# Row maxima one sequence ahead in the first steps of a fused attention and routed-expert kernel, two ahead from step 3

**Profiler page.** How to read it: one execution, slowest core, us unless ns; L and a number is a source line. 1 busy time by engine, 2 the same in 40 slices (tenths; PEclk the granted TensorE clock), 3 DMA queues, 4 the chain that set the end, 5 groups by cost and what they waited for, 6 DMA issues and landing times.

```text
span 313.5 us, 13099 instructions
## 1 busy us (share of the span) xinstructions
PE 288.7 (92%) x5323; PEld 219.8 (70%) x5323; DVE 220.0 (70%) x539; ACT 209.2 (67%) x383; POOL 118.8 (38%) x139
## 2 busy tenths in 40 slices
PE   8799987969787999999999999999999999998983
PEld 3456545846565788878888888888888887874651
DVE  4685995589996576676757666675866667686953
ACT  2424075554568778777877878777777877577871
POOL 3334054012047546364463626445363322211600
PEclk9999998999999999999999999999999999998998
DMA  7698499481315242232314232231423223018431
GB/s 199 176 238 183 109 278 251 138 226 43 91 33 140 59 117 58 72 91 66 88 56 116 56 103 71 61 86 52 122 54 83 71 57 84 20 59 234 136 109 33
DMA packets 46666, 33.88 MB, mean 108 GB/s; under 512 B 5032, under 2 KB 43944, under 8 KB 46480
## 3 DMA queue, kind: packets, MB, share of 16 engines
q1 hardware_dynamic: 42448, 26.83, 32.2%
q0 software_dynamic: 2496, 5.12, 6.1%
q10 hardware_dynamic: 1664, 1.10, 1.4%
HBM read 13.17 MB, written 6.75 MB: 64 GB/s over the span
## 4 chain that ended last, share of the span: by engine, by line
PE 67%; DVE 15%; ACT 5%; issue 5%; DMA 4%; POOL 2%; SPq 0%; ACTq 0%; DVEq 0%
PE bank L1323 13%; PE bank L1331 11%; PE bank L1273 11%; PE bank L1222 10%; DVE row_max L774 4%; PE bank L1230 3%; PE bank L1136 3%; PE bank L1143 3%; PE bank L1307 3%; ACT probs L711 2%; DVE w_slots L938 2%; PE bank L1293 2%; PE bank L1315 2%; PE bank L1152 2%; PE bank L1129 1%
## 5 line engine op out<-in xcount | busy, mean ns | idle before, releaser
L774 DVE TENSOR_REDUCE row_max<-bank 128x2 f32<-128x512 f32 (+3 forms) x176 | 106.3, 636 | 23.9 <-PE bank L1210 20.0
L711 ACT ACTIVATE probs<-bank 128x512 f32<-128x512 f32 (+1 forms) x176 | 90.1, 557 | 30.8 <-PE bank L1230 30.0
L1222 PE MATMUL bank<-qk_stack 64*64 64x64 bf16 (+3 forms) x1024 | 61.3, 236 | 9.1 <-DVE row_max L774 4.2
L527 POOL DMA_INDIRECT expert_rows<-y_slot,token_of x39 | 38.6, 991 | 65.3 <-DVE y_slot L1012 54.8
L1202 PE MATMUL bank<-qk_stack 64*64 64x64 bf16 (+3 forms) x1024 | 61.4, 236 | 0.9 <-DMA qk_stack<-parts 0.9
L1222 PEld LDWEIGHTS bank<-qk_stack 64*64 64x64 bf16 x1024 | 34.3, 107 | 25.4 <-issue 11.7
L687 ACT ACTIVATE w_slots<-w_all 128x1156 f32 x39 | 45.5, 1167 | 4.9 <-issue 2.2
L1006 DVE TENSOR_TENSOR hT<-bank,w_slots 128x512 f32<-128x512 f32 x39 | 27.0, 692 | 31.0 <-PE bank L1323 31.0
L1273 PE MATMUL bank<-probs,v_diag 128*32 128x64 f32 (+3 forms) x1024 | 46.9, 311 | 1.0 <-issue 0.8
L513 POOL DMA_INDIRECT xs_slot<-normalised_rows,from_row x39 | 38.1, 976 | 23.3 <-PE bank L1230 12.1
L1323 PE MATMUL bank<-xsT_slot,w_slots 128*128 128x128 f32 x312 | 44.3, 285 | 0.0
(11 more groups left out here) (132 smaller groups left out, 373.3 us busy)
## 6 DMA issues: line engine op xcount, KB each, us to landing
qk_stack<-parts SPq DMA_DIRECT2D x120, 64.0 KB, 2.0
qk_stack<-parts SPq DMA_DIRECT2D x32, 128.0 KB
w_all<-w_experts SPq DMA_DIRECT2D x8, 512.0 KB, 5.7
normalised_rows<-xn_all SPq DMA_DIRECT2D x4, 512.0 KB, 7.7
xn_all<-expert_rows SPq DMA_DIRECT2D x8, 256.0 KB, 4.5
out<-xn_all SPq DMA_DIRECT2D x7, 256.0 KB, 2.7
x_all<-x SPq DMA_DIRECT2D x3, 512.0 KB, 7.7
xs_slot<-normalised_rows,from_row POOLq DMA_INDIRECT x39, 2.6
```

The lines of the kernel that those rows point to most:

```text
L527: pool.indirect_dma_start(y_dram[:, :], bass.IndirectOffsetOnAxis(token_of[:, t:t + 1], axis=0), y_slot[:, t % 3, :], None).then_inc(S[f"y ...
L711: act.activation(probs[:, m % PROBS, 0:w], bank[:, 0:w], ACT.Exp).then_inc(emptied, 1)
L774: dve.tensor_reduce(row_max[b % 2][:, n, pairs[0]:pairs[-1] + 1], bank[:, 0:ln_u * len(pairs)].rearrange("p (c k) -> p c k", k=ln_u), AX.X ...
L1222: pe.matmul(bank[rows, c * ln_u:(c + 1) * ln_u], k[rows, p, kb * BLK:(kb + 1) * BLK], q[rows, p, kb * BLK:], start=(c == 0), stop=False, s ...
```

**Old kernel.**

| what | value |
|---|---|
| median of 3 runs | 320.81 us (317.63 to 322.53) |
| profiled execution | 315.59 us |
| its span | 313.5 us |
| TensorE matmul (PE) | 288.7 us, 92% |
| TensorE weight load (PEld) | 219.8 us, 70% |
| VectorE (DVE) | 220.0 us, 70% |
| ScalarE (ACT) | 209.2 us, 67% |
| GpSimd (POOL) | 118.8 us, 38% |
| chain that ended last | PE 67%, DVE 15%, ACT 5%, issue 5%, DMA 4% |

**Computes.**

```python
xn = layernorm(x)                                   # (16, 256, 128)
q, k, v = (xn @ W.T + xn @ B.T @ A.T * 2 for each)  # 16 heads of 8
s = q k^T / sqrt(8) + slope_h * (i - j), causal
attn = (softmax(s) v) @ Wp.T
e = argmax(xn @ Wr + br)                            # one of 8 experts per token
ffn = relu(xn @ W1[e] + b1[e]) @ W2[e] + b2[e]      # 128 -> 512 -> 128
out = x + attn * silu(ffn)
```

**Patch.** The maxima of sequence 1 leave the stretch ahead of the loop. Steps 0, 1 and 2 take the maxima of sequences 1, 2 and 3 (`partner`), those of sequence 4 stand alone at the ends of steps 2 and 3 (`LONE_MAX`), and from step 3 on they are two ahead as before. The eleven units stand in places 0 to 3 of a step (3, 3, 3, 2), places 4 and 5 have none, and the products with v (`values`) are all in their own step. The routed tiles begin one place later and stand in other places. Ahead of the loop the moments of tiles 16 to 23 come from sums and sums of squares by ScalarE, and VectorE takes those of tiles 24 to 31 in one run; the projection of sequence 3, two transposes and all logits follow the maxima of sequence 0. The input and experts are loaded in another order.

```diff
-GROUPS = ((0, 1), (2, 3), (4, 5), (6, 7), (8, 9), (10,))
+GROUPS = ((0, 1, 2), (3, 4, 5), (6, 7, 8), (9, 10), (), ())
 NG = len(GROUPS)
-BURSTS = ((0, 1, 2, 3), (4, 5, 6, 7), (8, 9, 10))
+LAST_MAX = 3
+BURSTS = GROUPS[0:4]
 NPV = len(BURSTS)
 BURST_OF = {u: n for n, units in enumerate(BURSTS) for u in units}
-BURST_AT = {2: (0, 0), 4: (0, 1), 0: (1, 2)}
+BURST_AT = {1: 0, 2: 1, 3: 2, 4: 3}
 PROBS = 8
 
 
 AHEAD = 4
-TURN_O, PROJECT, TURN_MAX, TURN_BACK, VALUES_OF, OUT = 1, 1, 2, 3, 3, 4
-
-
-ROWS_TURN = 3 * NG + 1
-TILE_OFFSETS = (1, 2, 4, 5)
+TURN_O, VALUES_OF, TURN_BACK, PROJECT, OUT, KEEP_O = 0, 4, 4, 4, 5, 5
+
+
+CLOSE = 3
+LONE_MAX = {(CLOSE - 1, 5): (0, 1, 2, 3), (CLOSE, 4): (4, 5, 6, 7), (CLOSE, 5): (8, 9, 10)}
+PARTS_AT = {(i, LAST_MAX): i + 1 for i in range(CLOSE)} | {(CLOSE, 5): CLOSE + 1} | {(i, 0): i + 1 for i in range(CLOSE + 1, NB - 1)}
+TURN_MAX_AT = {(i, 4): i + 1 for i in range(CLOSE)} | {(CLOSE, 5): CLOSE + 1} | {(i, 2): i + 1 for i in range(CLOSE + 1, NB - 1)}
+LOAD_MAX_AT = {(i, 5): i + 1 for i in range(CLOSE + 1)} | {(i, 3): i + 1 for i in range(CLOSE + 1, NB - 1)}
+
+
+def partner(i):
+    return i + 1 if i < CLOSE else i + 2
+
+
+
+ROWS_TURN = 3 * NG + 2
+TILE_OFFSETS = (2, 3, 5, 6)
 TURNS = [ROWS_TURN + t // 4 * NG + TILE_OFFSETS[t % 4] for t in range(SLOT_TILES + 1)]
 PLACES = [divmod(g, NG) for g in TURNS]
 TILES_AT = {place: (t,) for t, place in enumerate(PLACES)}
...
-EXPERT_AT = {(0, g): g for g in range(NG)} | {(1, 1): 6, (1, 2): 7}
+EXPERT_AT = {(0, 0): (0, 1), (0, 1): (2,), (0, 2): (3,), (0, 3): (4,), (0, 4): (5,), (1, 1): (6,), (1, 2): (7,)}
...
-CROW_AT = (1, 4)
-CROW_SPREAD_AT = (1, 5)
-FIRST_WEIGHTS_AT = (2, 5)
...
-XT_AT = {(0, g): (g + 3,) for g in range(2, 6)}
-LOGITS_AT = {divmod(g + 1, NG): ms for (_, g), ms in XT_AT.items()}
-CHOOSE_AT, COUNT_AT, RANK_AT, SLOTS_AT = (1, 0), (1, 1), (1, 2), (1, 3)
+CROW_AT = (2, 4)
+CROW_SPREAD_AT = (2, 5)
...
+FIRST_WEIGHTS_AT = (3, 2)
...
+XT_AT = {(0, 3): (5,), (0, 4): (6, 7), (0, 5): (8,)}
+LOGITS_AT = {divmod(i * NG + g + 1, NG): ms for (i, g), ms in XT_AT.items()}
+CHOOSE_AT, COUNT_AT, RANK_AT, SEGMENTS_AT, SLOTS_AT = (1, 0), (1, 1), (1, 2), (1, 3), (1, 4)
...
-IDS_AT, TILE_EXPERTS_AT = (2, 3), (2, 4)
-PROJECT_FIRST = {6: 2, 8: 3}
-TURN_FIRST = {(0, 4): 2, (0, 7): 3, (0, 9): 4}
-LOGITS_FIRST = {(0, 3): 0, (0, 5): 1, (0, 7): 2, (0, 9): 3, (1, 0): 4}
-MOMENTS_FIRST = {(0, u): 13 + u for u in range(3, NU)} | {(1, u): 24 + u for u in range(8)}
-MAX_FIRST = (1, 2)
+IDS_AT, TILE_EXPERTS_AT = (2, 4), (2, 3)
+BETWEEN_AT = (SEGMENTS_AT, TILE_EXPERTS_AT)
+PROJECT_FIRST = {8: 2}
+TURN_FIRST = {5: 2}
+XT_LATE = (3, 4)
+SQUARED = range(16, 24)
+MOMENTS_LATE = range(24, NT)
...
                 if b == 0:
                     load_x(3, 16, 24)
+                    load_x(4, 24, 32)
                     load_const_rows(sp, 1, 1, 2)
                 if b == 1:
-                    load_x(4, 24, 32)
                     load_const_rows(sp, 2, 2, STACKS)
-            load_max_rows(0)
+                if b == 2:
+                    load_max_rows(0)
...
-                    if g == TURN_MAX + 1:
-                        if i + 1 < NB:
-                            load_max_rows(i + 1)
-                    if i > 0 and g == TURN_MAX + 2 and i + 3 < NB:
-                        store_q(sp, i + 3, 2)
-                        store_k(sp, i + 3, 2)
+                        store_both(i + 3, g)
+                        store_q(sp, i + 3, g)
+                        store_k(sp, i + 3, g)
+                    if (i, g) in LOAD_MAX_AT:
+                        load_max_rows(LOAD_MAX_AT[i, g])
                     if (i, g) in EXPERT_AT:
-                        load_expert(EXPERT_AT[i, g])
...
+            pool.wait_ge(S["sums_done"], len(SQUARED))
+            pool.tensor_scalar(sums[:, 1, :], sums[:, 0, :], -1.0 / D, None, ALU.mult).then_inc(S["means_done"], 1)
+            for c in (1, 4):
+                pool.tensor_scalar(stats[:, SQUARED.start:SQUARED.stop, c], sums[:, 0, :], 1.0 / D, None, ALU.mult).then_inc(S["means_kept"], 1)
+            pool.memset(stats[:, SQUARED.start:SQUARED.stop, 5], 0.0).then_inc(S["means_kept"], 1)
             third_part(2)
...
+            def row_sum(n):
+                act.wait_ge(S["x_in3"], 16)
+                act.activation(unused[:, n - SQUARED.start], x_all[:, n, :], ACT.Identity,
+                               accum_out=sums[:, 0, n - SQUARED.start:n - SQUARED.start + 1]).then_inc(S["sums_done"], 1)
+
+            def row_square(n):
+
+                act.wait_ge(S["means_done"], 1)
+                act.activation(unused[:, n - SQUARED.start], x_all[:, n, :], ACT.Square, bias=sums[:, 1, n - SQUARED.start:n - SQUARED.start + 1],
+                               accum_out=stats[:, n, 2:3]).then_inc(S["squares_done"], 1)
...
             keep_xT(2)
+            for n in SQUARED:
+                row_sum(n)
             first_part(2)
-            keep_xT(3)
             second_part(2)
+            for n in SQUARED[0:4]:
+                row_square(n)
+            max_rows(0)
+            for n in SQUARED[4:]:
+                row_square(n)
             first_part(3)
-            keep_xT(4)
+            for m in XT_LATE:
+                keep_xT(m)
             second_part(3)
-            max_rows(0)
             deviation(2)
...
-                    if i + 1 < NB and g == TURN_MAX:
-                        max_rows(i + 1)
+                    if i + 1 < NB and g == VALUES_OF:
+                        keep_v(i + 1)
...
+                    if i + AHEAD < NB and g == PROJECT:
+                        first_part(i + AHEAD)
+                    if (i, g) in TURN_MAX_AT:
+                        max_rows(TURN_MAX_AT[i, g])
+                    if g == KEEP_O:
+                        keep_o(i)
+                    if i + AHEAD < NB and g == PROJECT + 1:
+                        second_part(i + AHEAD)
...
-            for b in range(2):
-                for u in range(3, NU) if b == 0 else range(8):
-                    unit_max(b, u)
-                    if (b, u) in MOMENTS_FIRST:
-                        n = MOMENTS_FIRST[b, u]
-                        last = moments(1 + n // 8, n, n + 1)
-                    if b == 0 and u in PROJECT_FIRST:
-                        remainder(PROJECT_FIRST[u])
-                    if (b, u) in LOGITS_FIRST:
-                        keep_logits(LOGITS_FIRST[b, u])
-                    if (b, u) == (1, 7):
-                        then(last)
-                        statistics(2)
-                if b == 0:
-                    for n in range(4):
-                        max_parts(0, n)
+            for u in range(3, NU):
+                unit_max(0, u)
+                if u in PROJECT_FIRST:
+                    remainder(PROJECT_FIRST[u])
+            for n in range(4):
+                max_parts(0, n)
+            last = moments(4, MOMENTS_LATE.start, MOMENTS_LATE.stop)
+            keep_logits(0)
+            keep_logits(1)
+            remainder(3)
+            keep_logits(2)
+            dve.wait_ge(S["means_kept"], 3)
+            dve.wait_ge(S["squares_done"], len(SQUARED))
+            then(last)
+            statistics(2)
+            for m in XT_LATE:
+                keep_logits(m)
...
-                    if i + 2 < NB and (i, g) not in (RANK_AT, SLOTS_AT, TILE_EXPERTS_AT):
-                        for u in units:
-                            unit_max(i + 2, u)
+                    if partner(i) < NB:
+                        for u in units[:-2] if (i, g) in BETWEEN_AT else units:
+                            unit_max(partner(i), u)
...
+                    if (i, g) == TILE_EXPERTS_AT:
+                        tile_experts()
+                    if (i, g) == (CLOSE, 5):
+                        for u in LONE_MAX[i, g]:
+                            unit_max(CLOSE + 1, u)
+                    if (i, g) in PARTS_AT:
+                        for n in range(4):
+                            max_parts(PARTS_AT[i, g], n)
...
+                    if g == PROJECT and i + AHEAD < NB:
...
+                    if (i, g) in ((CLOSE - 1, 5), (CLOSE, 4)):
+                        for u in LONE_MAX[i, g]:
+                            unit_max(CLOSE + 1, u)
...
-                    if b + 2 < NB:
-                        stack_ready(b + 2)
+                    if partner(b) < NB:
+                        stack_ready(partner(b))
+                    if b == CLOSE - 1:
+                        stack_ready(CLOSE + 1)
...
-            for b in range(2):
-                for u in range(NU):
-                    max_scores(b, u)
-                    if b == 0 and u in PROJECT_FIRST:
-                        project(PROJECT_FIRST[u])
-                    if (b, u) in TURN_FIRST:
-                        turn(TURN_FIRST[b, u])
-                    if (b, u) in LOGITS_FIRST:
-                        route(LOGITS_FIRST[b, u])
-                    if (b, u) == MAX_FIRST:
-                        turn_max(0)
```

(115 more changed lines are left out.)

45 lines of the change are left out of this document (10 added, 35 removed).

**Predicted.** Before attention and in steps 0 to 3 the prediction took TensorE as not alone the bound, with ScalarE waiting behind VectorE's maxima. Terms -2.7 + 1.4 + 1.0 + 0.8 = +0.5 us, with more idle time perhaps filled, gave 320.0 us, range 311 to 328.

**Outcome.** New time over old: 1.042, so slower.

The kernel with the change takes 331.09 us (median of 10 runs, 328.95 to 337.32), the kernel before 320.56 us beside it (median of 10, of which one took 649.79 us). The ratio is 1.042, 95% interval 1.035 to 1.050: slower, where "no change" was forecast, and outside the range of 311 to 328 us.

The account below looks back on a forecast made before the run.

Parts of the forecast that it names:

- no change: Whole kernel: 320.0 us, within 2% of before, given chance 0.51.
- 2.7 us earlier: Start of step 0: expected at 39.0 us, as sequence 1's maxima (7.0 us of VectorE) and half its moments leave.
- ScalarE's added work: Ahead of step 0: 32 row sums and squares, 0.40 us apart, take about 12.8 us on a partly idle ScalarE.
- worth nothing here: A little padding removed on TensorE: no time gained or lost.
- leaving +1.4: Ends of steps 2 and 3: sequence 4's lone maxima, 7.0 us, mostly swallowed by TensorE's 5.6 us idle, +1.4 us.
- The hand-overs of the maxima to their own scores: Four steps: the load and small operations ahead are covered only by places without units; 0.25 us each, +1.0 us.
- The steady steps only change their order: Steady steps: the same work in another order, no time in the sum.
- The routed tiles end two places later: End of the kernel: less attention left to cover scatter and gather; half of TensorE's 1.54 us idle, +0.8 us.
- The strongest way to end slower: Four hand-overs each stall 2.0 us and VectorE, full in step 2, delays the routing 7.0 us: 333 us at worst.
- 328 if half comes: Milder case of stalled hand-overs and delayed routing: half the loss comes, giving 328 us.
- Slower: Whole kernel: slower by over 2%, chance 0.22.

**Why the prediction was wrong.**

The forecast was 320.0 us, no change, in a range of 311 to 328 us; the change took 331.09 us. The main cause is two moved blocks of work in the first steps: the row maxima taken one sequence ahead instead of two, and the constant rows (the products of the biases with the second weights, and their spreading) moved from step 1 to the end of step 2. With the maxima two ahead again, the stretch ahead of the loop as before, the constant rows back in step 1 and the four small VectorE operations on the maxima one place later, the kernel took 319.73 us, 1.003 of before (0.997 to 1.010) where the change took 1.042. The small operations moved alone, from step 4 on, left the steady steps as they were, so the first two carry it; what those operations do in steps 0 to 3 was not run alone. The maxima two ahead alone, with the old start, gave 1.028, the constant rows alone 1.018. By these ratios the one-ahead order costs about 1.4 points and the constant rows 2.5, with or without the other; by the medians of the same kernels (331.1, 325.5, 327.6, 319.7 us) 5.6 to 7.9 and 3.5 to 5.8 us. Both are shown, their shares only that well.

A good part of the loss could be had back in another way: with both blocks left where the change puts them, 15 padding matmuls ahead of the loop and the experts' loads issued behind the maxima of sequence 1 together took the kernel to 324.46 us, 1.017.

- Step 0 was forecast at 39.0 us, 2.7 us earlier. Wrong, and by the wrong term. The prediction let ScalarE's added work hold the start back, 32 sums and squares of 0.40 us, 12.8 us in all. There are 16: eight sums 0.29 us apart and eight squares 0.39 us apart, about 5.5 us in all, and behind them ScalarE waited for TensorE again (1.79 us before its next copy). What held the start back was the clock: TensorE idled 2.20 us for the first maxima, the clock fell to 1.2 GHz and stayed there for 13.6 us, to the end of the stretch; a projection took 2.05 us instead of 1.13. In the five variants that kept this stretch step 0 started at 42.2 to 43.8 us, before had 41.7. The small logits products and transposes without padding in between did not bring the clock back; with 15 padding matmuls, seven of them in the idle time, it stayed at 2.4 GHz and step 0 started at 37.3 us. The prediction called the padding that the change removes "worth nothing here": that is the first failing step. It used no row's granted clock.
- The maxima of one sequence that leave the start come back alone, without scores beside them, at the ends of steps 2 and 3, with TensorE's idle 5.6 us to swallow them, "leaving +1.4". This is the failing step with the largest term in the sum. The idle time was read in the wrong place: half of it, 2.83 us of 60 to 70 us, lies in step 1, where none of these maxima stand. Step 2 and step 3 of before, as windows:

```profile
78.90:95.50 16.60, 13.24 (x358) 9.53 (x350) 16.39 (x59) 9.95 (x22) 4.23 (x4) 1.00 0.24 63
95.50:112.00 16.50, 14.66 (x278) 11.74 (x278) 9.57 (x20) 13.27 (x25) 9.78 (x10) 1.00 0.37 96
```

  In step 2 TensorE idled, but VectorE, which has to reduce every one of the maxima, was full (16.39 of 16.60 us); in step 3, to which seven of the eleven came, TensorE idled only 1.8 us. Kernels that differ in one ahead or two ahead, with the constant rows in step 1 and but for the small operations' place, start step 0 at 42.2 and 41.7, step 3 at 98.9 and 95.5 and step 4 at 121.5 and 113.4 us: 7.6 us are lost between steps 0 and 4. That is as much as the 7.0 us of lone maxima, and the chain in step 3 runs through them, but the hand-overs below are in it too; the runs don't separate the two.
- The hand-overs of the maxima to their own scores, 0.25 us each under a load of 2.0 us to landing. Too small. The 2.0 us were the median of other transfers, the 64 KB of q and k; and before the load come the small VectorE operations and a transpose. In the change's own trace TensorE idles 1.97 us for those of sequence 3 and 2.50 us for those of sequence 4, both on the chain that ended last, where the four hand-overs had 1.0 us in the sum. The load itself gets in the way once the start is early: with the padding alone TensorE stood for 4.09 us before step 1; with the experts issued behind the maxima and the same padding that wait was gone and the kernel took 324.46 instead of 331.59 us. Six experts of 512 KB stand in step 0 before and after, but the change issues all of them ahead of the maxima's load, and the prediction didn't weigh that.
- The constant rows, moved from step 1 to the end of step 2, were not in the sum at all, and are by the ratios the largest effect of one moved block: back in step 1 alone they took the kernel from 331.09 to 327.58 us. Their 4.0 us of TensorE work came to stand in two places without score units, where VectorE had 1.92 us of work in 6.7, instead of beside VectorE's queue.
- "The steady steps only change their order", worth nothing. Each took 18.4 instead of 18.06 us in the profiles, some 3 us in all. Its cause stays open: taking 0.8 us of VectorE work out of place 0 left them as they were, tiles in place 0 made them 18.84. The same 18.4 us stand in the kernel that took 1.003 of before, so a loss in the total is not shown for them.
- The routed tiles end two places later, +0.8 us for the tail. Not there: 39.6 us from step 13 on against 40.0.

The clock fell in the first steps too: from step 0 to step 4 its mean was 0.98 before and 0.86 after, and these steps took 70.3 and 82.9 us. An estimate from these rows: if all of TensorE's time at half clock had been waited for, it would be worth 0.14 x 82.9 - 0.02 x 70.3 = 10 of the 12.6 us. It comes with the waits: the kernels of one and of two ahead with the constant rows in step 1 have 0.91 and 0.93 over 79.3 and 71.7 us, at most 2.1 of their 7.6 us by the same working. No run kept the clock up in these steps with the change's order, so how much of the loss the waits are worth without it is open.

The strongest way to end slower was named in the right place, hand-overs that stall and a VectorE that is full in step 2, but it was sized by hand and not by rows, and its "328 if half comes" is 325.6 by its own terms (320.8 - 2.7 + 7.5). Slower was given 22%, because the sum let idle time of TensorE stand for room. Not tried: the padding and late experts together with the constant rows in step 1, so whether a one-ahead start can gain at all is open.

**What to carry to other kernels.**

Idle time of one engine is room for moved work only where the work is put, and only if the engine that the work also needs has room in the same stretch; ask which engine is full there, and give each moved block a term of its own, the ones that look like tidying included. If work is taken out of the start, look at what keeps TensorE's clock up once it is gone, and at what stands in the DMA queue ahead of the small load that the next step waits for. With maxima two sequences ahead, what produces them had a whole step of slack; one ahead, each delay of a producer shows.

**What the runs showed of the hardware.**

- TensorE counted as busy for 13.54 of 13.60 us with fp32 transposes, a projection and logits products of 8 columns, and in the end six padding matmuls of 512 columns, and yet stayed at 1.2 GHz. With seven such bf16 matmuls in the idle time ahead of it and eight between its parts the same work ran at 2.4 GHz. A high busy share is no sign of a high clock. The Trainium skill's Perfetto Trace Analysis, section Matmul Optimizations, asks for matmuls back-to-back in batches because the engine scales its power with utilization; here the products stood back-to-back for 13.6 us, and the clock stayed low.
- The same 128x128 bf16 comparison took GpSimd 18.59 / 32 = 0.58 us, and VectorE 1.30 / 8 = 0.16 us in three of its four groups (the first took 4.04 us).
- ScalarE's sum of a 128x128 tile is two instructions, 0.30 and 0.19 us, but the next starts 0.29 us after the last; the sum of squared deviations, with a bias, 0.39 and 0.19 us, one every 0.39 us.
